# Where the FC1 weights are split into two bf16 halves, and which engine asks for their loads

### What is the reference?

```python
def _dequant(q, scales, g):                       # g = 128
    K, N = q.shape
    w = (q.astype(jnp.float32) - 128.0).reshape(K // g, g, N) * scales[:, None, :]
    return w.reshape(K, N)
# x: (8, 2048, 1024); xn = layernorm(x)
# out = x + attention(xn) + ffn(xn)
# ffn(x):
h = layernorm(x) * ln_gamma + ln_beta             # (2048, 1024) on each core
y = silu(h @ _dequant(fc1_q, fc1_scales) + fc1_bias)   # fc1_q: (1024, 4096) int32
z = y @ _dequant(fc2_q, fc2_scales) + fc2_bias         # fc2_q: (4096, 1024) int32
return x + 0.5 * z
```

### What was edited?

The Copy into the high half moves from ScalarE to VectorE (tensor_copy, behind a wait for the scalar_tensor_tensor), with the subtraction directly behind it. The loads of pieces 3 to 63, which ScalarE asked for after its Copies, are asked for on the SyncE queue, each pair once the scalar_tensor_tensor three pieces earlier is done. The 16 transposing loads of chunk 1's activations (emit_ht_prefetch(1)) move in program order from behind block 0 to ahead of it, so that on the SyncE queue they stand ahead of the first weight loads.

```diff
--- before.py
+++ after.py
@@ -1076,50 +1076,31 @@
         def emit_dq1_unit(fb, g):
             k = fb * ND + g
 
-            if k < 3:
-                @block.sync
-                def _(sync, g=g, fb=fb, k=k):
-                    if k == 0:
-                        sync.wait_ge(lev.h, LEV_P1)
-                        sync.wait_ge(shh[0].h, shh_total[0])
-                        sync.wait_ge(shh[1].h, shh_total[1])
-                    rd(sync, ldq[k % 3], B_dqq[k % 3][:], q1_h[g, fb])
-                    dq_ld[k] = rd(sync, ldq[k % 3], B_dqs[k % 3][:], s1_h[g, fb])
+            @block.sync
+            def _(sync, g=g, fb=fb, k=k):
+                if k == 0:
+                    sync.wait_ge(lev.h, LEV_P1)
+                    sync.wait_ge(shh[0].h, shh_total[0])
+                    sync.wait_ge(shh[1].h, shh_total[1])
+                if k >= 3:
+                    sync.wait_ge(ve.h, ve_stt1[k - 3])
+                rd(sync, ldq[k % 3], B_dqq[k % 3][:], q1_h[g, fb])
+                dq_ld[k] = rd(sync, ldq[k % 3], B_dqs[k % 3][:], s1_h[g, fb])
 
             @block.vector
             def _(vector, g=g, fb=fb, k=k):
                 vector.wait_ge(ldq[k % 3].h, dq_ld[k])
-                if k >= 3:
-                    vector.wait_ge(ac.h, ac_cp1[k - 3])
-                    vector.wait_ge(ve.h, ve_dq[k - 3])
-                i = vector.scalar_tensor_tensor(PD1[k % 3][:, 0:512], B_dqq[k % 3][:], -128.0,
-                                                B_dqs[k % 3][:], ALU.add, ALU.mult)
-                ve.inc(i)
+                vch(vector, vector.scalar_tensor_tensor(PD1[k % 3][:, 0:512], B_dqq[k % 3][:],
+                                                        -128.0, B_dqs[k % 3][:],
+                                                        ALU.add, ALU.mult))
                 ve_stt1[k] = ve.n
-
-            @block.scalar
-            def _(scalar, g=g, fb=fb, k=k):
-                scalar.wait_ge(ve.h, ve_stt1[k])
                 dst = slice(g * FF + fb * 512, g * FF + (fb + 1) * 512)
-                i = scalar.activation(A_w1h[:, dst], PD1[k % 3][:, 0:512], AF.Copy)
-                ac.inc(i)
-                ac_cp1[k] = ac.n
-                if k + 3 < 8 * ND:
-                    fb2, g2 = (k + 3) // ND, (k + 3) % ND
-                    rd(scalar, ldq[k % 3], B_dqq[k % 3][:], q1_h[g2, fb2])
-                    dq_ld[k + 3] = rd(scalar, ldq[k % 3], B_dqs[k % 3][:], s1_h[g2, fb2])
-
-        def emit_dq1_sub(fb, g):
-            k = fb * ND + g
-
-            @block.vector
-            def _(vector, g=g, fb=fb, k=k):
-                vector.wait_ge(ac.h, ac_cp1[k])
-                dst = slice(g * FF + fb * 512, g * FF + (fb + 1) * 512)
+                vch(vector, vector.tensor_copy(A_w1h[:, dst], PD1[k % 3][:, 0:512]))
                 i = vector.tensor_tensor(C_w1l[:, dst], PD1[k % 3][:, 0:512], A_w1h[:, dst],
                                          ALU.subtract)
                 ve.inc(i)
                 ve_dq[k] = ve.n
+
 
         def emit_fc1_unit(tc, fc):
             k = tc * NF + fc
@@ -1196,15 +1177,11 @@
                        hh[1][tc * 512:(tc + 1) * 512, g * 128:(g + 1) * 128], transpose=True)
                 ht_ld[tc] = lh[s1_].n
 
+        emit_ht_prefetch(1)
         for fb in range(8):
             for g in range(ND):
                 emit_dq1_unit(fb, g)
-                if g >= 1:
-                    emit_dq1_sub(fb, g - 1)
-            emit_dq1_sub(fb, ND - 1)
             ve_dqblk[fb] = ve.n
-            if fb == 0:
-                emit_ht_prefetch(1)
             if fb >= 1:
                 for fc in range(4 * (fb - 1), 4 * (fb - 1) + 4):
                     emit_fc1_unit(0, fc)
```

### What does the profiler show before the change?

How to read it: one execution, slowest core, us unless ns; L and a number is a source line. 1 busy time by engine, 2 the same in 40 slices (tenths; PEclk the granted TensorE clock), 3 DMA queues, 4 the chain that set the end, 5 groups by cost and what they waited for, 6 DMA issues and landing times.

```text
span 2873.5 us, 26720 instructions; the slowest of 8 cores (2858.8 to 2873.5 us)
## 1 busy us (share of the span) xinstructions
PE 2303.2 (80%) x10296; PEld 1038.1 (36%) x10500; DVE 682.9 (24%) x910; ACT 753.9 (26%) x882; POOL 276.3 (10%) x547
## 2 busy tenths in 40 slices
PE   0349999997788787525569999999455999999998
PEld 0114444443343343212224444444211444444443
DVE  3432412113533333332220000000044221221122
ACT  3221321112232242156653333333244000000000
POOL 1000000000000000002213334333200000000000
PEclk9869999998898898767789999999755999999999
DMA  7624532212211111175542121121355312222220
GB/s 234 155 61 94 117 99 48 59 30 88 98 66 57 52 44 37 39 189 146 147 125 59 59 69 49 59 88 57 134 202 199 141 59 88 88 88 88 103 103 15
DMA packets 249870, 268.25 MB, mean 93 GB/s; under 512 B 181216, under 2 KB 181232, under 8 KB 249360
## 3 DMA queue, kind: packets, MB, share of 16 engines
q1 hardware_dynamic: 172672, 136.89, 16.7%
q10 hardware_dynamic: 73888, 107.50, 12.2%
q0 software_dynamic: 3184, 22.14, 2.4%
HBM read 157.41 MB, written 75.50 MB: 81 GB/s over the span
## 4 chain that ended last, share of the span: by engine, by line
PE 72%; DMA 8%; ACT 7%; DVE 6%; issue 4%; ACTq 1%; SPq 1%; POOL 1%; DVEq 0%; POOLq 0%
PE P L349 42%; PE P L1359 22%; PE P L860 7%; DMA B_dqs<-s 3%; DMA B_dq2s<-s 2%; DMA hxn<-B_sl 2%; ACT L1104 1%; SPq L199 1%; ACT L1307 1%; ACT L803 1%; DVE B_dq2f L1298 1%; DVE C_w2l L1315 1%; PE PTp L836 1%; DMA hy<-B_yst 1%; ACT A_w2h L1307 1%
## 5 line engine op out<-in xcount | busy, mean ns | idle before, releaser
L1359 PE MATMUL P<-A_w2h,B_ygh 128*128 128x512 bf16 x1004 | 395.1, 394 | 108.2 <-DVE C_w2l L1315 106.9
L349 PE MATMUL P<-B_hth,A_w1h 128*128 128x512 bf16 x1003 | 387.1, 386 | 97.5 <-ACT B_yf L1148 96.2
L349 PE MATMUL P<-B_htl,A_w1h 128*128 128x512 bf16 x1004 | 387.8, 386 | 48.8 <-DVE C_w1l L1119 47.6
L1359 PE MATMUL P<-C_w2l,B_ygh 128*128 128x512 bf16 x1003 | 395.9, 395 | 4.0 <-DVE C_w2l L1315 3.0
L1359 PE MATMUL P<-A_w2h,B_ygl 128*128 128x512 bf16 x1004 | 396.7, 395 | 1.4 <-issue 0.4
L349 PE MATMUL P<-B_hth,C_w1l 128*128 128x512 bf16 x1003 | 386.4, 385 | 1.0
L349 PE MATMUL P<-B_xth,C_wh 128*128 128x512 bf16 x502 | 193.3, 385 | 164.9 <-DMA B_xtl<-hxn 96.7
L1148 ACT ACT_TABLE_LOAD x128 | 164.2, 1283 | 384.7 <-PE P L349 303.0
L349 PEld LDWEIGHTS P<-B_hth,A_w1h 128*128 128x128 bf16 x1024 | 101.7, 99 | 271.5 <-issue 155.2
L1359 PEld LDWEIGHTS P<-A_w2h,B_ygh 128*128 128x128 bf16 x1024 | 102.1, 100 | 259.5 <-issue 146.3
L349 PE MATMUL P<-B_xtl,C_wh 128*128 128x512 bf16 x502 | 193.3, 385 | 0.7 <-issue 0.2
(11 more groups left out here) (147 smaller groups left out, 2558.1 us busy)
## 6 DMA issues: line engine op xcount, KB each, us to landing
hy<-B_yst ACTq DMA_DIRECT2D x64, 512.0 KB, 5.8
B_ygh<-hy SPq DMA_DIRECT2D x32, 512.0 KB, 3.9
B_ygl<-hy SPq DMA_DIRECT2D x32, 512.0 KB, 4.8
B_dq2q<-q SPq DMA_DIRECT2D x32, 512.0 KB, 3.8
B_dq2s<-s SPq DMA_DIRECT2D x32, 512.0 KB, 4.7
B_dqq<-q ACTq DMA_DIRECT2D x61, 256.0 KB, 4.2
B_dqs<-s ACTq DMA_DIRECT2D x61, 256.0 KB, 4.9
A_x<-x POOLq DMA_DIRECT2D x16, 512.0 KB, 28.3
```

The costliest lines, as they stand in the source:

```text
L349: i = tensor.matmul(psum_ap, lhsT[a][lslc(g)], rhsT[b][rslc(g)], start=(n == 0), stop=(n == 23))
L1359: i = tensor.matmul(P[pb + h2][:, 0:512], (B_ygh, B_ygl)[a][:, fc * 256 + jj * 128:fc * 256 + (jj + 1) * 128], (A_w2h, C_w2l)[c][:, fc * D ...
```

### How long did it take before?

| what | value |
|---|---|
| four timed runs | 2871.48, 2871.98, 2917.22, 3230.19 us (median 2894.6) |
| profiled execution, its own time | 2875.06 us |
| span of the profiled core (core 2) | 2873.5 us, clock 0.898 |
| TensorE busy over the span | 2303.2 us (80%) |
| VectorE, ScalarE busy over the span | 682.9 us (24%), 753.9 us (26%) |
| 1225 to 1530 us, table loads of ScalarE on the Copy's line (L1104) | 64, mean 1283 ns |
| 1225 to 1530 us, table loads on the Silu's line (L1148) | 29, mean 1283 ns |
| 1225 to 1530 us, high x high matmuls of FC1, idle just before them | 96.3 us, of which 95.9 us until the Silu (ACT B_yf L1148) |
| 1225 to 1530 us, subtraction into the low half (P[4], P[5]) | 43, mean 690 ns |
| all TensorE matmuls of FC1's high x high group | 1003 recorded of 1024 issued |

### Did it help?

The kernel now needs 3.0% less time.

The changed kernel takes 2790.4 us (median of 7 runs, 2784.58 to 2795.58) against 2883.3 us before (median of 10, 2871.48 to 3283.78); the ratio is 0.970, 95% interval 0.968 to 0.972. Four of the ten executions before (2917.22 us and above), and none of the seven after, ran in a second, slower state, in which part of the chip shows a lower clock; the ratio leaves these out, and the median of the six others is 2874.9 us. The profiled execution took 2795.58 us, with a span of 2793.9 us on core 2, clock 0.915.

The account below looks back on a forecast made before the run. ScalarE's program order, Silus behind eight Copies waiting for loads, was taken to bind FC1 chunk 0; ending it at 1449 instead of 1544 us saves 95 us, less 7 for late blocks, 88: 2784 us, range 2764 to 2822.

Parts of the forecast that it names:

- Silus follow their matmuls: FC1 chunk 0: with Copies, their 64 table loads and the load issues off ScalarE, each Silu runs right behind its matmuls.
- TensorE the limit at full clock: FC1 chunk 0: four units are 96 matmuls at 0.22 us, 21 us; 32 units take 169 us.
- VectorE at 2.3 us a piece, 18.5 us a block, loads allowing one every 2 us: FC1 chunk 0: VectorE's three operations with gaps take 2.3 us a piece; loads allow about 2 us a piece.
- The term that had no row of its own: VectorE in FC1 chunk 0: the moved Copy, reading PSUM, costs 0.69 us a piece, from a PSUM copy of 691 ns.
- The 16 transposing loads ahead of the first weights, block 0 ready 9 us later, at 1277 us: Start of FC1 chunk 0: 16 loads of 1.26 us delay first weights from 1234 to about 1254 us.
- 7 us off for late blocks, since stores and weight loads share the DMA engines: FC1 chunk 0: y stores and weight loads share DMA engines in a shorter time, cutting the saving from 95 to 88 us.
- The way to no gain, loads landing in 7 to 9 us: FC1 chunk 0: pieces every 3 us or more, TensorE stalls at lower clock; saving 50 us, 2822 us; no separate chance given.

### Why was the prediction right?

**The main cause.** In chunk 0 of FC1 the weights are made in 64 pieces, eight to a block, and a block feeds four units of TensorE, each of which ends with a Silu on ScalarE. Before the change ScalarE's program put eight waits for weights (a Copy of a piece, and the request for a later one) in front of every four Silus, and TensorE, which may run only two units ahead of the Silus, stood idle behind them: 90.1 us in FC1 before, 2.0 us after (median of eight cores). The clock fell with it, to 0.81 of 2.4 GHz over chunk 0 (1262 to 1544 us); after, it is 0.98 (1277 to 1450 us). FC1, from its first transposing load to its last matmul, went from 822.3 to 730.8 us, and the kernel to a ratio of 0.970. Of the 91.5 us, 88 are idle time that is gone; 13 are lost to the later first matmul; the 17 that this leaves over are, by my estimate, what the clock gave back.

That it is the order, and not the load on ScalarE or the queue of the loads, was shown by runs. With only the Copy put back on ScalarE the kernel took 1.003 of the time before (FC1 821.0 us). With only the load requests put back it took 0.998 (FC1 815.9 us), though ScalarE then was busy for 27.6 of 120 us. With those requests still on ScalarE, but one Silu after every second piece, FC1 took 746.2 us and the kernel 0.979. The order holds two things, the Silus behind the pieces and the requests for weights behind the Silus; no run separates these. Either duty alone keeps the eight waits in ScalarE's order, so that neither half of the change gave a gain in the kernel's time without the other. Both of these runs kept the transposes ahead, though, which makes the first matmul 13 us late: from first to last matmul of FC1 they took 758 and 752 us, against 772 before and 667 after, so a half is worth 14 to 20 of 105 us there. No run has one half of the change with the transposes in their old place. The Copy's work does count once the order is right: with the Copy on ScalarE and the Silus between, FC1 took 774.5 us, with seven short waits for weights.

**"Silus follow their matmuls", TensorE the limit at full clock.** Right: 97 recorded matmuls in 21 us at clock 1.00 in the middle of the chunk, and 638 in 140 us in the later chunks.

**VectorE at 2.3 us a piece, 18.5 us a block, loads allowing one every 2 us.** Right for block 0, which ran from 1259.1 to 1276.8 us, 17.7 us. Over all 64 pieces, 1259.1 to 1416.9 us, it was 2.47 us a piece or 19.7 us a block, with waits for loads (12.7 us between 1290 and 1400 us) and a scalar_tensor_tensor of 0.76 and not 0.70 us. TensorE's four units take 21 us, so what kept VectorE and the loads off its path was a margin of little more than 1 us a block, not the 2.5 us of the forecast. The term that had no row of its own, a cast from PSUM, was taken from an fp32 PSUM copy (691 ns) and measured 692 ns. A cast of the same size from SBUF takes 427 ns in the kernel before the change:

```profile
L790 DVE CAST B_ph<-B_pf 128x512 bf16<-128x512 f32 x28 | 11.9, 427 | 86.6 <-ACT B_pf L776 86.6
```

The Trainium skill, page "VectorE: DVE Perf Modes", section "Why PSUM operands drop a tier", says that an fp32 source in PSUM keeps VectorE at its plain rate. The 692 against 427 ns agree with that.

**The 16 transposing loads ahead of the first weights, block 0 ready 9 us later, at 1277 us.** The event was right, the first matmul at 1277.3 us. The difference was mis-sized: the first matmul before was at 1263.6 and not 1268 us, and over the cores it came 13.3 us later in its stage (63.7 against 50.4 us). As a price of the whole change it was hardly real: with the transposes back behind block 0, FC1 took 729.0 us against 730.8, since the same 20 us of queue time then stood between blocks 0 and 1 and TensorE waited 13.8 us there, at a clock that fell to 0.50.

**7 us off for late blocks, since stores and weight loads share the DMA engines.** No block was late. Its size held on two cores (7.3 and 7.1 us of waits) and was too large for the others (median 2.0 us). These stops came through stores of y, 12.0 and 13.6 us in landing, for whose buffer GpSimd waited, and the Silu for GpSimd. That the number fits there is luck.

**The sum.** I had 95 us less 7, 88 us, and 2784 us; FC1 gave 91.5 us (median of the cores), and the time is 2790.4 us against 2874.9, 84.5 us less. On the profiled core FC1 ended 89 us earlier and the span shrank by 79.6, because FC2 took 9.5 us more there (795.8 against 786.3 us from first to last matmul), of which its median over the cores shows only 1.4. In FC2 TensorE waited 124.5 us for weights on that core, against 109.9 before; nothing in FC2 was changed, and why it waited longer is open.

**The way to no gain, loads landing in 7 to 9 us.** It didn't come: the scales landed in 4.4 us (median) although loads ran without a pause, and VectorE was busy for 19.1 of 21 us in the middle of the chunk.

**Where the reasoning failed,** after the prediction, was in what each half is worth. I expected 2832 us with the Copy alone put back and 2840 with the requests alone put back, so that about half of the gain would be left, and the kernel's time showed none of it. For the Copy I had counted ScalarE's eight Copies right (15.3 us) and the part with the Silus at 14 us; it took 21.8 in a block that ends with the y stores' issues, as every second one does, and 16.2 in the next. After its wait TensorE ran two units in 12 to 13 us and not in 10.7, and all of it stands one after the other because of the order.

### What carries over to other kernels?

An engine's program order is a chain of waits: before counting how busy an engine is, read what its instructions wait for, and whether something urgent (here the Silu that frees a PSUM bank) stands behind something that waits for memory. An engine may be idle for most of a stage and still set its pace, and taking one of two such duties off it can bring little while taking both brings nearly everything. Where a duty can't be moved, placing the urgent instruction between the waiting ones got back 70 of 85 us of FC1 here with the load requests, and 47 of 90 with the Copies.

### What did the runs show of the hardware?

GpSimd's subtraction in the y path (128x256, fp32 less bf16) got slower while VectorE worked almost without a pause (19.1 of 21 us), and recovered when it stopped. Groups by line, changed kernel, 1290 to 1400 us and then 1600 to 1800 us:

```profile
L1149 POOL TENSOR_TENSOR B_yst<-B_yf,B_yst 128x256 bf16<-128x256 f32 x38 | 29.8, 804 | 3.1 <-POOL B_yst L1145 0.5
...
L1149 POOL TENSOR_TENSOR B_yst<-B_yf,B_yst 128x256 bf16<-128x256 f32 x74 | 48.0, 670 | 5.4
```

In the kernel before it was 671 ns in both stretches, and 668 with the Copy alone put back on ScalarE. VectorE's scalar_tensor_tensor went from 695 to 770 ns between 1290 and 1400 us, with single ones of 1.09 us, while its cast and its subtraction, which read PSUM, stayed at 692. The Trainium skill, page "SBUF — State Buffer", section "🔬 SBUF: two separate sides", says that a VectorE instruction with two SBUF inputs and a GpSimd instruction that reads SBUF take one port pair in turns. The trace agrees in which instructions were slowed, and only the scalar_tensor_tensor has two SBUF inputs; no run here takes one of them away to prove it. GpSimd was busy for 46 of these 110 us, and on the chain to TensorE it stands only next to a store of y; VectorE's pieces got some 0.07 us longer.

In the kernel before, every Copy and every Silu has a table load of 1283 ns of its own, even where the same function follows itself: one Copy's table load begins at 1374.32 us and the next one's at 1376.23, 1.91 us apart, of which 0.60 us are the Copy.
